# Three joints of a tower of mixers reordered, and ffn 2 begun inside attention 2

**Profile.** One profiled execution on the slowest core, in us unless ns is written; L12 is line 12 of the kernel. 1 busy time (PEld: TensorE's weight loads), 2 busy tenths in 40 slices (PEclk: granted clock), 3 DMA queues, 4 the chain that ended last, 5 costly groups with the idle time before them and its releaser, 6 DMA issues.

```text
span 1296.4 us, 22196 instructions
## 1 busy us (share of the span) xinstructions
PE 1094.0 (84%) x9318; PEld 874.6 (67%) x9318; DVE 705.8 (54%) x1397; ACT 418.1 (32%) x679; POOL 204.6 (16%) x178
## 2 busy tenths in 40 slices
PE   6799969898999999999999928999799960899980
PEld 4788846676656587887878717777567750788870
DVE  6677747777666533354454566888677741011102
ACT  3556623673322232130403111221475610111110
POOL 1101112202311100000000023444201115000005
PEclk8899989998999999999999968999899965899995
DMA  8000040000000000000000010000000003977723
GB/s 285 33 2 2 2 201 1 1 1 2 1 1 1 1 1 2 1 2 1 2 1 1 2 41 1 1 1 1 1 2 2 2 1 110 358 292 291 292 88 95
DMA packets 19580, 68.71 MB, mean 53 GB/s; under 512 B 5221, under 2 KB 12006, under 8 KB 13858
## 3 DMA queue, kind: packets, MB, share of 16 engines
q1 hardware_dynamic: 14994, 61.86, 12.8%
q0 software_dynamic: 4496, 5.54, 1.4%
HBM read 59.36 MB, written 8.00 MB: 52 GB/s over the span
## 4 chain that ended last, share of the span: by engine, by line
PE 61%; DVE 21%; ACT 6%; issue 5%; POOL 4%; DMA 2%; SPq 0%; DVEq 0%; POOLq 0%; ACTq 0%
PE ps L819 11%; PE ps L1251 6%; PE ps L1361 5%; PE ps L1354 5%; PE ps L809 5%; PE ps L1236 4%; PE ps L1099 3%; PE ps L1200 2%; PE ps L1213 2%; DVE work L1862 2%; DVE work L1861 2%; DVE stats L1761 2%; PE ps L1302 2%; PE ps L1223 2%; PE ps L903 2%
## 5 line engine op out<-in xcount | busy, mean ns | idle before, releaser
L686 POOL TENSOR_TENSOR var_eps<-moments,c_eps 92x4 f32<-92x4 f32 x31 | 7.5, 243 | 756.9 <-DVE mean L1768 756.8
L1251 PE MATMUL ps<-work,w2a 128*128 128x368 f32 x256 | 80.1, 474 | 3.6 <-issue 3.6
L1709 ACT ACTIVATE work<-ps 128x512 f32<-128x512 f32 x38 | 22.7, 597 | 163.1 <-PE ps L1354 163.1
L1251 PEld LDWEIGHTS ps<-work,w2a 128*128 128x128 f32 x256 | 48.4, 190 | 33.7 <-issue 4.2
L2319 DVE COPY work<-ps 128x256 f32<-128x256 f32 x19 | 8.1, 425 | 91.8 <-PE ps L1345 91.8
L1437 ACT ACTIVATE work<-work 92x736 f32<-92x736 f32 x64 | 52.2, 820 | 15.9 <-DVE work L1862 15.5
L903 PE MATMUL ps<-ident,work 92*92 92x92 f32 x512 | 50.6, 252 | 5.9 <-ACT work L1437 5.0
L1777 DVE TENSOR_TENSOR h<-h,ps 92x1024 f32<-92x1024 f32 x20 | 24.3, 1216 | 55.4 <-PE ps L1260 24.6
L1466 ACT COPY work<-ps 92x736 f32<-92x736 f32 x64 | 46.7, 771 | 24.0 <-PE ps L903 23.5
L903 PEld LDWEIGHTS ps<-ident,work 92*92 92x92 f32 x512 | 43.6, 129 | 15.2 <-ACT work L1437 7.2
L1302 PE MATMUL ps<-wf,work 128*92 128x256 f32 x192 | 48.0, 393 | 6.1 <-DVE h L2228 5.3
(11 more groups left out here) (319 smaller groups left out, 2648.2 us busy)
## 6 DMA issues: line engine op xcount, KB each, us to landing
w2a<-in_W SPq DMA_DIRECT2D x20, 1024.0 KB, 7.1
w<-in_W SPq DMA_DIRECT2D x10, 1024.0 KB, 7.2
wf<-in_W SPq DMA_DIRECT2D x8, 1024.0 KB, 7.4
w2a<-in_w2a SPq DMA_DIRECT2D x1, 4096.0 KB, 12.3
w2a<-in_w SPq DMA_DIRECT2D x2, 1280.0 KB, 5.1
sorted_x<-zrow SPq DMA_DIRECT2D x19, 128.0 KB, 2.2
work<-sorted_x SPq DMA_DIRECT2D x19, 128.0 KB, 7.2
sorted_y<-work POOLq DMA_DIRECT2D x19, 128.0 KB, 5.3
```

Of the source, the lines that this page charges most:

```text
L1251: last = pe.matmul(pb[:, m, 0:CH], wt[:, j, m * P:(m + 1) * P], a2_uv[:, b, j, :], start=(b == 0 and j == 0), stop=(b == 1 and j == 7))
```

**Old kernel.**

| what | us |
|---|---|
| time, median of 3 runs | 1302.22 (1301.64 to 1302.63) |
| the profiled execution: time / span | 1298.45 / 1296.4 |
| PE busy / DVE busy / ACT busy / POOL busy over the span | 1094.0 / 705.8 / 418.1 / 204.6 |
| output product of attention 2, chunk 3 (L1251) | 729.98 to 750.02 |
| quantisation of chunk 2 on VectorE beside it (L2146 to L2109) | 728.48 to 738.60, so 10.1 |
| gate and up of one group at the full clock (L819 x24) | 3.84 |
| transposes of one group's hidden rows (L1290 x6) | 0.63 |
| one group of ffn 2, from one L1290 to the next (809.57 to 816.79) | 7.2 |
| 800 to 820 us: PE busy / DVE busy of 20 us | 20.00 / 16.58 |
| 752 to 774 us: PE busy of 22 us; granted clock | 1.09; 0.58 |

**Task.**

```python
h = tok(x)                                  # silu(gate) * emb
h = h + attn0(layernorm(h))                 # softmax attention, 16 heads
h = h + ffn0(layernorm(h))                  # xk = mu*x + (1-mu)*x_prev; r * (relu(xk @ W_k)**2 @ W_v)
h = h + attn1(layernorm(h))                 # linear attention
h = h + ffn1(layernorm(h))                  # top-2 of 8 experts by a gate, and a shared one
h = h + attn2(layernorm(h))                 # ternary factors u, v
h = h + ffn2(layernorm(h))
h = h + attn3(layernorm(h))
h = h + ffn3(layernorm(h))                  # top-1 of 8 experts

def ffn2(x):                                # fp4 quantisation, blocks of 16, of both operands
    gate, up = fp4_linear(x, w_gate), fp4_linear(x, w_up)        # 256 -> 704
    return fp4_linear(silu(gate) * up, w_down)                   # 704 -> 256
```

**Modification.**

- ffn 2 begins inside attention 2's last chunk. In the output product of chunk 3 (64 matmuls, two halves of 32) TensorE does gate and up of ffn 2's group 0 between the halves. The split of the ffn 2 weights (ScalarE's copy, GpSimd's subtraction), the high and low part of chunk 0, silu, product and quantisation of hidden group 0 lie beside it. The two tiles concerned move to places that attention 2 leaves free.
- Chunk 3 of ffn 2's input is no longer quantised in a stage of its own, but one group at a time by VectorE and GpSimd in ffn 2's groups 1 to 4; its transposes lie in group 5.
- The unused transposes of a next chunk at attention 2's end go away.
- Into ffn 0: the sum of the first chunk's two parts, its scaling and its mixing come before attention 0's last two chunks are added to `h`.
- Into ffn 1: the small cast (`picks`) comes before attention 1, and the gates are copied in between the last chunk's sum and its statistics.
- Token chunk 3: two silu buffers for one, and silu and product before the first scores are shifted.
- The chains' semaphore counts run through without figures by stage.

Core of the diff:

```diff
     def attn2():
             yield ("gT", u)
+            if u == UNROLL - 1:
+                yield from (("gate", 0, 0), ("up", 0, 0))
...
# TensorE
+                        if m == 0 and u == UNROLL - 1:
+                            pe.wait_ge(w2_low, 1)
+                            gate_up(0, 0)
                     done(last, ("gT", u))
...
-            for _ in loop(pe, "xquant"):
-                quantised_T(("qT",), 1)
-            pe.wait_ge(w2_low.sem, w2_low.before("ffn2"))
             for _ in loop(pe, "ffn2"):
-                gate_up(0, 0)
                 gate_up(0, 1)
                 for k in range(UNROLL * G):
...
+                    if k == X_QUANTISED:
+                        quantised_T(("qT",), NCHUNK - 1 + G, f2_last_x)
# GpSimd
+                    if stage == "attn2":
+                        for u in range(UNROLL - 1):
+                            root(u)
+                        pool.wait_ge(w2_high, 1)
+                        pool.tensor_tensor(f2_w_parts[1].bitcast(F32R), wf1[:, 0:2 * KB * I2], f2_w_parts[0],
+                                           ALU.subtract).then_inc(w2_low, 1)
+                        hidden_rows(0)
+                        root(UNROLL - 1)
+                        continue
                     if stage == "ffn2":
                         for k in range(UNROLL * G):
+                            if k > 0:
+                                hidden_rows(k)
+                            if 1 <= k <= G:
+                                last_rows(k - 1)
# ScalarE
+                    if u == UNROLL - 1:
+                        sc.copy(f2_w_parts[0].bitcast(F32R), wf1[:, 0:2 * KB * I2]).then_inc(w2_high, 1)
+                        high_part(0)
+                        high_part(1)
+                        silu(0, 0)
                     pb = slots.filled(sc, ("gT", u))
# VectorE, attention 2
+                    if u == UNROLL - 1:
+                        bring(0)
                     if u > 0:
                         v.wait_ge(rstd_ready.sem, rstd_ready.at(u))
                         quantise_rows(G * (u - 1))
+                        if u == UNROLL - 1:
+                            hidden(0, 0)
                         store_rows(("qT", u), u - 1)
                     add_to_h(u, ("y", u), False)
# VectorE, ffn 2
-                bring(0)
-                hidden(0, 0)
-                bring(1)
                 for k in range(UNROLL * G):
+                    if k == X_QUANTISED + 1:
+                        store_rows(("qT",), NCHUNK - 1)
                     if k + 1 < UNROLL * G:
                         hidden(*divmod(k + 1, G))
+                    if k == 0:
+                        bring(1)
+                        v.wait_ge(rstd_ready.sem, rstd_ready.before("ffn2"))
+                    elif k <= G:
+                        quantise_last_rows(k - 1)
...
# VectorE, attention 0
+                    if k == 0 and layer == 0:
+                        embedded(3)
                     if s_ is not None:
                         shift(s_)
                     if k == 0 and layer == 0:
-                        embedded(3)
                         statistics(3, lambda: -3)
...
+                    if k == NGROUP and layer == 0:
+                        first_whole_x()
+                if layer == 0:
+                    first_mixed()
                 for u in (NCHUNK - 2, NCHUNK - 1):
                     add_to_h(u, ("y", u), True)
# VectorE, attention 1
                 gating(0)
-                add_to_h(3, ("y", 3), True)
+                into_h(3, ("y", 3), True)
+                gates_in(0)
+                slots.emptied(v, ("y", 3))
+                statistics(3)
# new on VectorE
+            def quantise_last_rows(g):
+                one = bass.ds(G * (NCHUNK - 1) + g, 1)
+                chain(v.tensor_scalar(f2_last_x[:, g, :], h[:, one, :].rearrange("p a d -> p (a d)"),
+                                      mean[:, one], rstd[:, one], ALU.subtract, ALU.mult))
+                to_sum(f2_last_x[:, g, :], T, D, [f2_last_xn[:, g, :], f2_last_ex[:, g, :], f2_last_s[G],
+                                                  f2_last_s[g], f2_last_s[G + 1]]).then_inc(x_rounded, 1)
```

More of the change, by code:

```diff
@@ L143, in ffn2 @@
     def ffn2():
-        ahead = [("gate", 0, 0), ("up", 0, 0), ("gate", 0, 1), ("up", 0, 1)]
+        ahead = [("gate", 0, 1), ("up", 0, 1)]
         yield from ahead
@@ L191, with __init__, up, now @@
     i = 0
[L195 to L201, removed]
-AHEAD = 1
+AHEAD = 1
+class Steps:
+    def __init__(self, sem):
+        self.sem, self.n = sem, 0
+    def up(self):
+        self.n += 1
+        return self.sem
+    def now(self):
+        return self.n
 class Signal:
@@ L231 @@
 UNITS = unit_lists()
+MADE_IN = {("gT", 0): "ffn1", ("gate", 0, 0): "attn2", ("up", 0, 0): "attn2"}
 class Slots:
@@ L241, in place @@
     def place(self, unit):
-        order = UNITS[Where.stage]
-        n = order.index(unit)
+        stage = Where.stage if unit in UNITS[Where.stage] else MADE_IN[unit]
+        n = UNITS[stage].index(unit)
         slot = n % NSLOT
         uses = lambda stage: len(range(slot, len(UNITS[stage]), NSLOT))
-        before = sum(uses(s) * BODIES[s] for s in STAGES[:STAGES.index(Where.stage)])
-        return slot, Where.i * uses(Where.stage) + (before + n // NSLOT)
+        before = sum(uses(s) * BODIES[s] for s in STAGES[:STAGES.index(stage)])
+        return slot, Where.i * uses(stage) + (before + n // NSLOT)
     def take(self, pe, unit, *sources):
@@ L455, in tower @@
         picks_set = sem("picks_set")
-        gT_low = signal("gT_low", ffn1=4)
+        gT_low = sem("gT_low")
         gate1 = signal("gate1", attn1=1, ffn1=3)
         w_quant = signal("w_quant", ffn1=4)
[L459 to L467, removed]
+        x_quant = sem("x_quant")
+        x_stored = sem("x_stored")
+        x_high2 = sem("x_high2")
+        x_in = sem("x_in")
+        w2_high = sem("w2_high")
+        w2_low = sem("w2_low")
+        x_rounded = sem("x_rounded")
+        h_rounded = sem("h_rounded")
+        h_quant = sem("h_quant")
+        silu_used = sem("silu_used")
         passed = sem("passed")
@@ L695, in bias_h, with rows_of, hidden_rows, last_rows @@
                                    ALU.add).then_inc(biased.up(), 1)
+            def rows_of(rounded, n, xn, ex, scales, to):
+                blk = lambda ap: ap.rearrange("p (b q) -> p b q", q=QB)
+                pool.wait_ge(rounded, n + 1)
+                chain(pool.tensor_tensor(xn, xn, ex, ALU.subtract))
+                return pool.tensor_tensor(blk(to), blk(xn), scales.unsqueeze(2).to_broadcast(
+                    [T, to.shape[-1] // QB, QB]), ALU.mult)
+            def hidden_rows(k):
+                xn, ex, _, scales, _ = (t[0:T] for t in q_scratch_h[k % 2])
+                rows_of(h_rounded, k, xn, ex, scales[:, 0:I2 // QB], f2_h[:, k % 2, :]).then_inc(h_quant, 1)
+            def last_rows(g):
+                rows_of(x_rounded, g, f2_last_xn[:, g, :], f2_last_ex[:, g, :], f2_last_s[g],
+                        f2_last_x[:, g, :]).then_inc(x_quant, 1)
             out_bias = {"attn0": (b0[:, 1, :], "attn0"), "attn1": (b_ln, "attn1"),
@@ L701, in _ @@
                     weights(pool, out_bias[stage][1])
[L702 to L707, removed]
                 if stage == "ffn1":
                     weights(pool, "attn2")
-                    pool.wait_ge(gT_low.sem, gT_low.before("ffn1") + 1)
+                    pool.wait_ge(gT_low, 1)
                     for lo, hi, high in uv_pieces:
@@ L1176, in quantised_T, with gate_up @@
                     for kb in range(KB):
-                        last = transpose_group(pb, f2_xq[:, g, :], g, kb)
+                        last = transpose_group(pb, x[:, g, :], g, kb)
                 done(last, unit)
+            def gate_up(u, g):
+                if g == 0:
+                    pe.wait_ge(x_in, u + 1)
+                for m, n in enumerate(("gate", "up")):
+                    pb = slots.take(pe, (n, u, g))
+                    for half in range(2):
+                        at = lambda kb: (m * KB + kb) * I2 + half * (I2 // 2)
+                        last = in_parts(pb[0:T, half, 0:I2 // 2],
+                                        lambda a, kb: f2_x_parts[a][:, u % 2, kb * CH + g * T:kb * CH + (g + 1) * T],
+                                        lambda b, kb: f2_w_parts[b][:, at(kb):at(kb) + I2 // 2])
+                    done(last, (n, u, g))
             pe.wait_ge(uv_low, len(uv_pieces))
@@ L1262, in _ @@
                     done(last, ("y", u))
-                    slots.emptied(pe, ("xT", u))
-            for _ in loop(pe, "xquant"):
-                quantised_T(("qT",), 1)
-            pe.wait_ge(w2_low.sem, w2_low.before("ffn2"))
+                    if u + 1 < UNROLL:
+                        slots.emptied(pe, ("xT", u))
             for _ in loop(pe, "ffn2"):
[L1270 to L1280, removed]
-                gate_up(0, 0)
```

(108 more changed lines are left out.)

109 lines of the change are left out of this document (37 added, 72 removed).

**Forecast.** TensorE was taken to bound most of the span, standing still at four places. Gains of 27 (ffn 2), 10 (ffn 0), 4 (ffn 1) and 3 (attention 0) sum to 44 us, hence 1258 us, expected range 1249 to 1269.

**After the run.** Change in run time: -2.5%.

The kernel after takes 1269.28 us (median of 4 runs, 1267.32 to 1270.01) against 1302.29 before: a ratio of 0.9745, with a 95% interval from 0.9728 to 0.9762. The profiled executions took 1298.45 and 1270.01 us, so between the two traces 28.4 us can be followed; the rest of the 33.0 us is that the profiled execution of before was 3.8 us under its median and that of after 0.7 over it, which no trace explains.

The account below looks back on a forecast made before the run.

Parts of the forecast that it names:

- the three other places: Into ffn 0, into ffn 1 and attention 0's second scores: forecast gains of 10, 4 and 3 us.
- the early start: Way into ffn 2: of 41.7 us before the first hidden transposes, 8.3 us of work remains, freeing 33.4 us.
- The step that failed: ffn 2's first groups: some 2.5 us of waiting once and 4 us for chunk 3's quarters come back, leaving 27 net.
- one wait of 2.5: Hidden group 1 of ffn 2: one group takes 9.6 us after chunk 3's statistics, so TensorE waits some 2.5 us once.
- the quarters of chunk 3's quantisation: ffn 2's groups: four quarters on VectorE, about 2.2 us each against 1.2 free in a 7.2 us group, cost 4 us.
- its way to a slower kernel: ffn 2: GpSimd's subtraction and VectorE block each other, TensorE stalls 10 us, 16 groups run 3 us longer: 1310 us; slower 0.02.
- Into ffn 0: Start of ffn 0: mixing leaves the path, so the square begins near 177.3, 10 us sooner.
- Into ffn 1: Start of ffn 1: transposes that waited 5.2 us for picks start 3.7 us sooner; 4 us with a better clock.
- The tokens: Attention 0: second scores waited 5.9 us for the last token product; statistics still precede the next shift, so 3 us gained.

**Why the prediction missed, point by point.**

The kernel went from 1302.3 to 1269.3 us, 33 us faster; 1258 us (44 faster) was forecast, with 1249 to 1269. The direction and the places were right, the sum was a third too large: 8.5 us more than forecast came back in ffn 2's first groups, the three other places gave 4.5 less, and some 3 were lost behind ffn 2. These are read from the two traces, 28.4 us apart where the medians are 33.0.

**Main cause of the measured outcome.** ffn 2 begins inside attention 2's last output product, 20 us of TensorE's work in which ScalarE and GpSimd had stood idle, and VectorE its last 11.4 us. The first hidden rows are transposed 46.6 us earlier than before; 12.5 of that was there before the output product began, so the early start gives 34.1 us. The forecast said 33.4, from the wait of 20.96 us and the slow beginning after it, less 8.3 us of work that remains (by its own rows, 3.84 us a group's products and 0.63 us a set of transposes, two of each make 8.9, so 32.8). With the joints into ffn 0 and ffn 1 and the token order changed but ffn 2 started as before, the kernel kept that wait and took 1289 us (ratio 0.992 for 0.9745).

A part of the 20.96 us that the forecast didn't name is a stall. In the kernel before GpSimd's subtraction of the ffn 2 weights fell on VectorE's normalisation of chunk 3, which took 7.16 us; beside the output product, with GpSimd idle, the same four operations took 1.37:

```profile
756.84 6.11 POOL L706 TENSOR_TENSOR wf_rounded<-wf,work_rounded 128x2816 fp32r<-128x2816 f32 x1
...
756.90 7.16 DVE L2146 TENSOR_SCALAR w<-h,mean,rstd 92x256 f32<-92x256 f32 x4 [1.39 <-POOL rstd L687]
```

VectorE was busy without a break from there to TensorE's next work, so 5.8 us of what the early start took off the path was this stall. The kernel after has one of the same kind, but beside TensorE's work, where it costs nothing.

**The step that failed** was what comes back in ffn 2's first groups. The forecast gave 6.5 us (one wait of 2.5, and 4 for the quarters of chunk 3's quantisation, 2.2 us each against 1.2 free in a group). The traces show 15.0 us, and with the quarters' rounding left out the kernel took 1257.9 us and 3.9 us came back: the quarters cost 11.2, three times the 4. Two things were mis-sized. A quarter takes VectorE 3.0 us and not 2.2, since its nine short operations keep more than a quarter of their length: a product took 1.22 us for the whole chunk and 0.42 for a quarter, a reciprocal 0.55 and 0.25, an operation on the scales 0.19 and 0.17. And the blocking beside GpSimd, which the forecast had only in its way to a slower kernel, takes 1.6 us more in three of these groups: two scale operations took 0.97 us for 0.18. With 5.7 us of hidden rows and 0.3 of sum, 10.6 us a group, where TensorE needs 7.2. VectorE, 83% busy before, had become the pace. TensorE, which waited, ran two of the down products of these groups at a lower granted clock (4.60 and 4.65 us for 2.92; 0.62 in the first), but VectorE's group is full without that. How the 11.2 us divide between the quarters' own length and the blocking is read from the lengths of operations alone: no run had the quarters without the stalls.

The Trainium skill, page SBUF — State Buffer, section "SBUF: two separate sides", calls the port pair that VectorE and GpSimd share an "exclusive lock": of a GpSimd operation and a VectorE operation that is in a two-port mode or has two SBUF inputs, whichever starts first holds it for its whole instruction. This case agrees in the overlaps with GpSimd's operations on hidden rows: scale operations of 0.18 us ended with GpSimd's operation (0.04 us behind it), and the maximum, the reciprocal and the product that reads PSUM kept their 0.88, 0.42 and 0.88 us. It doesn't agree for GpSimd's power that gives `rstd`, which began ahead of VectorE's normalisations and didn't hold them; there the measurement decides (its figures stand in the last section).

That it is a matter of who meets whom, two runs show. When GpSimd took a quarter one group later, the stalls went from the hidden rows' scales to the quarter's (1.11 and 1.15 us for 0.17) and the group took 11.0 us. When GpSimd did nothing for the quarters, its work on hidden rows followed at once and the stalls fell there too, 1273.5 us: it is not the amount of GpSimd's work. A third run shows that VectorE is full: when it added the output before the quarter, TensorE waited for GpSimd instead of for the sum, at 10.9 us a group. And quantised in one piece ahead of hidden group 1, chunk 3 cost 13.0 us for 11.2, 1269.2 us in all: the gain of spreading it was never large. In the kernel before most groups of ffn 2 had no such stall, as GpSimd's 3.1 us lay on VectorE's sum, idle time, product and maximum; single ones, 1.06 to 1.18 us for 0.18, stood at 792, 840 and 871 us.

**The first step, and chunk 3's transposes.** One wait of 2.5 us in group 1 was forecast; it was 2.67. Another 2.4 us were overlooked: with the quarters out, the step from group 5 to group 6 took 12.1 us for 9.7. Chunk 3's transposes, which the forecast left out of the count there, now stand in it (0.9 us), and the product behind them ran at a granted clock of 0.67, 4.33 us for 2.92. The wait for the sum ahead of them, 2.4 us, was there before as well (2.2). With the quarters in, TensorE comes too late to wait for that sum, and the step takes 8.2 us.

**Into ffn 0.** 10 us were forecast, as mixing leaves the path, and 9.3 measured (1.3 us ahead at attention 0's end, 10.6 at the product of the squared k). The mechanism held.

**Into ffn 1.** 4 us were forecast from transposes that no longer wait 5.2 us for a small cast; 2.1 were left at the stage's end. The transposes did start earlier, but not at the gating's end: they waited 3.0 us for the sum of the last chunk, whose PSUM slot they take. And the gates' early copy released GpSimd's casts of attention 2's weights early, onto VectorE's normalisation, which took 5.62 us for 1.36: the same blocking.

```profile
308.94 5.62 DVE L1780 TENSOR_SCALAR xhat<-h,mean,rstd 92x256 f32<-92x256 f32 x4
...
310.50 1.88 POOL L737 CAST uT_high<-w2a 128x2048 fp32r<-128x2048 f32 x1
```

**The tokens.** 3 us forecast, 1.3 measured; TensorE's wait of 5.9 us for the last token product is gone, but later scores waited 2.2 us for the shifted ones. How the moved operations share the rest was not tried.

**After ffn 2.** The forecast let the gain stand to the end. It was 31.9 us when attention 3 began and 29.7 some 30 us later, where TensorE worked at a lower clock than before: windows of 10 us over the same work, early in attention 3 (busy times of PE, PEld, DVE, ACT and POOL, the granted clock, the DMA share and GB/s), first of the kernel after,

```profile
898.20:908.20 10.00, 7.83 (x87) 6.50 (x88) 8.96 (x11) 8.43 (x13) 0.00 (x0) 0.68 0.01 3
...
908.20:918.20 10.00, 10.00 (x75) 6.91 (x77) 6.38 (x11) 6.44 (x11) 0.00 (x0) 0.81 0.01 2
```

then of the kernel before:

```profile
930.00:940.00 10.00, 7.95 (x112) 6.36 (x112) 9.04 (x11) 8.89 (x14) 0.00 (x0) 0.83 0.01 2
...
940.00:950.00 10.00, 8.94 (x94) 6.21 (x91) 7.31 (x14) 6.91 (x12) 0.00 (x0) 1.00 0.01 2
```

From 904 to 912 us the kernel after was granted 0.50, the lower of the clock's two levels. Why isn't settled: this work is untouched by the change. Of the six other kernels, three lost the same 2.2 to 2.3 us there and three at most 0.2. Another 1.3 us went after that, which no experiment followed.

**What to carry to other kernels.**

Before work is spread over the groups of a stage that TensorE bounds, add up VectorE's group with each small operation at its own measured length, not at its share of the columns: here an engine at 83% had 1.2 us free in a group and was given 4.6. Then lay GpSimd's operations over VectorE's order and see which they meet; a gap in the sequence that looks idle may be what keeps them apart, and moving GpSimd's work may only move the stall, as here. Look for such stalls on the old critical path too. The large gain here came from the other kind of place, a stretch of 20 us in which TensorE worked, ScalarE and GpSimd did nothing and VectorE was done half-way.

**What the runs showed of the hardware.**

GpSimd's operations and some of VectorE's block each other for whole instructions, both ways. The high and low split of ffn 2's inputs (L2228), 0.92 us alone, took 6.28 beside GpSimd's subtraction of the weights, in the timeline of the kernel after:

```profile
719.87 6.16 POOL L753 TENSOR_TENSOR wf_rounded<-wf,work_rounded 128x2816 fp32r<-128x2816 f32 x1 [49.55 <-ACT work_rounded L1709]
720.53 6.28 DVE L2228 TENSOR_TENSOR xT_low<-w,xT_rounded 128x736 fp32r<-128x736 f32 x1 [4.49 <-ACT xT_rounded L1676]
...
753.00 0.92 DVE L2228 TENSOR_TENSOR xT_low<-w,xT_rounded 128x736 fp32r<-128x736 f32 x1
...
753.16 2.29 POOL L715 TENSOR_TENSOR w<-w 92x704 f32<-92x704 f32 x1 [4.76 <-DVE w L2163]
```

The first stall cost nothing, as it ended at 726.81 and TensorE was at the first half of the output product until 727.58. In the second pair GpSimd came second and took 2.29 us for 1.67, which lies ahead of TensorE's 2.67 us wait in group 1. What I had not expected is that the smallest operations suffer most: 44 elements a row, 0.18 us, waited 0.8. Not every GpSimd operation holds VectorE: the power that gives `rstd` (L701, 4 elements a row, 1.01 us alone) began at 25.40 in the kernel after, VectorE's normalisations began 0.67 us later and kept 0.40 us each, and it was the power that ended late, after 1.91 us.
